# Linear attention of a hybrid layer: both heads of a pair in one step, with one masking product over all three blocks of the scores

### Which function is being tuned?

```python
...
def attention(x, w_qkv, b_qkv, w_out, b_out, omega, quad_nodes, quad_weights):   # 16 heads of 8
    q, k, v = split(x @ w_qkv.T + b_qkv)
    def features(z):
        zn = z / max(norm(z), 1e-12)
        proj = einsum('bhtd,rhdm->rbhtm', zn, omega)              # 2 nodes x 32 features per head
        prf = exp(clip(proj * sqrt(2 s) - s, -20, 20)) / sqrt(32)
        return proj ** 2 / sqrt(32) * prf * sqrt(quad_weights)
    # linear attention with cumulative sums over the tokens: causal, no softmax
    ctx = einsum('bhtf,bhtfd->bhtd', qf, cumsum(kf outer v))
    den = max(einsum('bhtf,bhtf->bht', qf, cumsum(kf)), 1e-6)
    return (ctx / den) @ w_out.T + b_out

def ffn(x, w_gate, w_up, w_down):              # every operand rounded to blocks of 16 FP4 values
    return fp4_linear(silu(fp4_linear(x, w_gate)) * fp4_linear(x, w_up), w_down)

def reference(x, ...):                         # x: 16 sequences x 256 tokens x 128 channels, float32
    x = x + attention(layernorm(x), ...)
    x = x + ffn(layernorm(x), ...)
    x = x + mixer(layernorm(x), ...)           # convolution, selective scan of 16 states, GLU
    x = x + ffn(layernorm(x), ...)
    return x
```

### Which lines change?

- `scores`, `mask` and `context` take both heads of a pair in one call. In `scores` the two heads' matmuls alternate, and the scores of a pair wait for the mask of the whole pair before it. In `context` the heads alternate within each half of the tokens.
- The mask multiplies all three blocks of both heads (2 x 384 columns) by a tile of three blocks: triangle, ones, triangle. GpSimd builds this tile at the start with one more instruction.
- `cross`, ScalarE's copy of the middle block, is gone, with its semaphore. The other semaphores of the attention count pairs instead of heads.
- The order of calls is new on all engines, in the attention and in the stages behind it (FFN, mixer, scans).

```diff
...
 
 
         ident = sb("ident", [P, P])
-        causal = sb("causal", [P, P])
+        causal = sb("causal", [P, 3, P])
         minus_half = sb("minus_half", [P, P])
         plus_half = sb("plus_half", [P, 1])
         wqkv = sb("wqkv", [P, 3 * C])
...
         sq_done = events("a_proj_squared", PAIRS)
         clipped = events("a_exp_clipped", PAIRS)
         feat_done = events("a_features", PAIRS)
-        s_ps = events("a_scores_in_psum", 2 * PAIRS)
-        s_diag_done = events("a_scores_masked", 2 * PAIRS)
-        s_cross_done = events("a_scores_cross", 2 * PAIRS)
-        ctx_ps = events("a_context_in_psum", 2 * PAIRS)
+        s_ps = events("a_scores_in_psum", PAIRS)
+        s_diag_done = events("a_scores_masked", PAIRS)
+        ctx_ps = events("a_context_in_psum", PAIRS)
         den_steps = events("a_denominator_steps", 2)
         ctx_t_done = events("a_context_t", 1)
         ctx_tok_ps = events("a_context_by_token_in_psum", 1)
...
                 pool.wait_ge(built, n)
                 pool.affine_select(out=ident[:], in_=ident[:], compare_op=ALU.not_equal, fill=1.0,
                                    base=0, pattern=[[-1, P]], channel_multiplier=1).then_inc(built, 1)
-                pool.affine_select(out=causal[:], in_=causal[:], compare_op=ALU.is_ge, fill=0.0,
-                                   base=0, pattern=[[1, P]], channel_multiplier=-1).then_inc(built, 1)
+                for k in (0, 2):
+                    pool.affine_select(out=causal[:, k], in_=causal[:, k], compare_op=ALU.is_ge,
+                                       fill=0.0, base=0, pattern=[[1, P]], channel_multiplier=-1
+                                       ).then_inc(built, 1)
 
             def constants_of_features():
...
             deviation_a(1)
             constants_of_features()
             residual_plus_bias(0)
+            residual_plus_bias(1)
             newton_step(0)
             newton_step(1)
-            residual_plus_bias(1)
             clip(1, 0)
             clip(1, 1)
             clip(1, 2)
             clip(1, 3)
             clip(1, 4)
             clip(1, 5)
+            clip(1, 6)
             deviation_f(0, 0)
-            clip(1, 6)
             clip(1, 7)
             hidden_round(0, 0, 1)
+            deviation_f(1, 0)
             deviation_b(0)
-            deviation_f(1, 0)
             hidden_round(1, 0, 1)
             read_out(0, 0)
             read_out(0, 1)
...
                 act.activation(sqf[:, n % SLOT_BUFFERS], bank[:, PROJ_BANKS[n % 2]], ACT.Square
                                ).then_inc(sq_done.sem, 1)
 
-            def cross(b, j, h):
-
-                n, m = PAIRS * b + j, 2 * (PAIRS * b + j) + h
-
-                act.wait_ge(s_ps.sem, m + 1)
-                act.wait_ge(s_diag_done.sem, m + 1)
-                if n >= S_BUFFERS:
-                    act.wait_ge(ctx_ps.sem, m + 1 - 2 * S_BUFFERS)
-                act.activation(s_sb[:, n % S_BUFFERS, h, P:SEQ], bank[:, SCORE_BANK + h, P:SEQ],
-                               ACT.Copy).then_inc(s_cross_done.sem, 1)
-
             def copy_context(b):
-                act.wait_ge(ctx_ps.sem, ctx_ps.at(b, 2 * PAIRS))
+                act.wait_ge(ctx_ps.sem, ctx_ps.at(b, PAIRS))
                 act.activation(ctx_t[:, b], bank[:, CONTEXT_BANK], ACT.Copy).then_inc(
                     ctx_t_done.sem, 1)
...
             copy_ffn_weights()
             features_in(0, 2)
             features_in(0, 3)
-            cross(0, 0, 0)
-            cross(0, 0, 1)
             features_in(0, 4)
-            cross(0, 1, 0)
-            cross(0, 1, 1)
             features_in(0, 5)
-            cross(0, 2, 0)
             features_in(0, 6)
-            cross(0, 2, 1)
-            cross(0, 3, 0)
-            cross(0, 3, 1)
-            cross(0, 4, 0)
-            cross(0, 4, 1)
-            cross(0, 5, 0)
             features_in(0, 7)
-            cross(0, 5, 1)
-            cross(0, 6, 0)
             features_in(1, 0)
-            cross(0, 6, 1)
-            cross(0, 7, 0)
             features_in(1, 1)
-            cross(0, 7, 1)
-            cross(1, 0, 0)
-            copy_context(0)
             features_in(1, 2)
             features_in(1, 3)
-            cross(1, 0, 1)
+            copy_context(0)
             features_in(1, 4)
+            features_in(1, 5)
             copy_att_t(0)
-            cross(1, 1, 0)
-            cross(1, 1, 1)
-            features_in(1, 5)
-            cross(1, 2, 0)
             features_in(1, 6)
             ffn_normalise(0, 0)
-            cross(1, 2, 1)
-            cross(1, 3, 0)
+            features_in(1, 7)
             x_magic(0, 0)
-            cross(1, 3, 1)
-            cross(1, 4, 0)
-            features_in(1, 7)
             copy_xqt(0, 0)
-            cross(1, 4, 1)
-            cross(1, 5, 0)
             ffn_tanh(0, 0, 0)
             ffn_tanh(0, 0, 1)
-            cross(1, 5, 1)
-            cross(1, 6, 0)
             h_magic(0, 0, 0)
+            copy_context(1)
             h_magic(0, 0, 1)
-            cross(1, 6, 1)
-            cross(1, 7, 0)
-            cross(1, 7, 1)
...
                 dve.wait_ge(sq_done.sem, n + 1)
                 if n >= SLOT_BUFFERS:
 
-                    dve.wait_ge(s_ps.sem, 2 * (n + 1 - SLOT_BUFFERS))
+                    dve.wait_ge(s_ps.sem, n + 1 - SLOT_BUFFERS)
                 dve.scalar_tensor_tensor(
                     feat[:, n % SLOT_BUFFERS], expf[:, n % SLOT_BUFFERS], scale_f[:],
                     sqf[:, n % SLOT_BUFFERS], ALU.mult, ALU.mult).then_inc(feat_done.sem, 1)
 
-            def mask(b, j, h):
-
-                n, m = PAIRS * b + j, 2 * (PAIRS * b + j) + h
-                dve.wait_ge(s_ps.sem, m + 1)
+            def mask(b, j):
+
+                n = PAIRS * b + j
+                if n == 0:
+                    dve.wait_ge(built, 9)
+                dve.wait_ge(s_ps.sem, n + 1)
                 if n >= S_BUFFERS:
-                    dve.wait_ge(ctx_ps.sem, m + 1 - 2 * S_BUFFERS)
+                    dve.wait_ge(ctx_ps.sem, n + 1 - S_BUFFERS)
                 dve.tensor_tensor(
-                    s_sb[:, n % S_BUFFERS, h].rearrange("p (k t) -> p k t", t=P)[:, 0:3:2],
-                    bank[:, SCORE_BANK + h, 0:SEQ + P].rearrange("p (k t) -> p k t", t=P)[:, 0:3:2],
-                    causal[:].unsqueeze(1).broadcast_to([P, TILES, P]), ALU.mult
+                    s_sb[:, n % S_BUFFERS],
+                    bank[:, SCORE_BANK:SCORE_BANK + 2, 0:SEQ + P],
+                    causal[:].rearrange("p k t -> p (k t)").unsqueeze(1).broadcast_to(
+                        [P, 2, SEQ + P]), ALU.mult
                 ).then_inc(s_diag_done.sem, 1)
 
             def attention_out(b):
...
             features(0, 0)
             clip(0, 1)
             features(0, 1)
-            mask(0, 0, 0)
             clip(0, 2)
-            mask(0, 0, 1)
+            mask(0, 0)
+            clip(0, 3)
             features(0, 2)
-            clip(0, 3)
             clip(0, 4)
-            mask(0, 1, 0)
-            mask(0, 1, 1)
             features(0, 3)
+            mask(0, 1)
             clip(0, 5)
-            mask(0, 2, 0)
+            mask(0, 2)
             features(0, 4)
-            mask(0, 2, 1)
             clip(0, 6)
-            mask(0, 3, 0)
-            mask(0, 3, 1)
+            mask(0, 3)
             features(0, 5)
-            mask(0, 4, 0)
-            mask(0, 4, 1)
+            mask(0, 4)
+            clip(0, 7)
             features(0, 6)
-            mask(0, 5, 0)
-            mask(0, 5, 1)
-            clip(0, 7)
-            mask(0, 6, 0)
+            mask(0, 5)
             features(0, 7)
-            mask(0, 6, 1)
+            mask(0, 6)
             features(1, 0)
-            mask(0, 7, 0)
-            mask(0, 7, 1)
             features(1, 1)
-            mask(1, 0, 0)
+            mask(0, 7)
+            mask(1, 0)
+            features(1, 2)
+            mask(1, 1)
+            features(1, 3)
             attention_out(0)
-            mask(1, 0, 1)
-            features(1, 2)
-            mask(1, 1, 0)
-            mask(1, 1, 1)
-            features(1, 3)
+            features(1, 4)
+            mask(1, 2)
             add_attention(0)
-            mask(1, 2, 0)
-            features(1, 4)
-            mask(1, 2, 1)
-            mask(1, 3, 0)
+            mask(1, 3)
+            features(1, 5)
             ffn_input_scales(0, 0)
-            mask(1, 3, 1)
+            mask(1, 4)
             ffn_input_round(0, 0)
-            mask(1, 4, 0)
-            features(1, 5)
-            mask(1, 4, 1)
             features(1, 6)
-            mask(1, 5, 0)
+            mask(1, 5)
+            features(1, 7)
             hidden_gate(0, 0, 0)
             hidden_gate(0, 0, 1)
-            mask(1, 5, 1)
-            features(1, 7)
-            mask(1, 6, 0)
+            mask(1, 6)
             hidden_scales(0, 0, 0)
+            mask(1, 7)
             hidden_scales(0, 0, 1)
-            mask(1, 6, 1)
```

(270 more changed lines are left out.)

5 lines of the change are left out of this document (removed).

### What does the profiler show before the change?

The page is one execution under the profiler, slowest core; times in us unless marked ns, Lnnn a source line. Parts: engine busy times, 40 slices in busy tenths (PEclk is TensorE's granted clock), DMA queues, the critical chain, the costliest instruction groups (busy, mean ns, idle before and its releaser), DMA issues.

```text
span 226.3 us, 2299 instructions; the slowest of 8 cores (221.4 to 226.3 us)
## 1 busy us (share of the span) xinstructions
PE 161.4 (71%) x573; PEld 84.4 (37%) x573; DVE 162.0 (72%) x315; ACT 114.9 (51%) x259; POOL 78.7 (35%) x118
## 2 busy tenths in 40 slices
PE   2580299999999996826734678594895877386565
PEld 0230154564555563625313244221221224143344
DVE  6378525655366777245987979999999996559980
ACT  0659358626756522316688638598435460342230
POOL 2713600001225104241006867175757762220700
PEclk9997559999999997695995589969589699858856
DMA  5830000000000000000019940069800000000001
GB/s 99 220 80 0 0 0 0 3 3 0 0 3 1 0 3 0 0 1 0 1 46 150 379 175 0 0 124 295 329 0 0 1 0 0 0 0 0 1 3 46
DMA packets 7679, 11.12 MB, mean 49 GB/s; under 512 B 2537, under 2 KB 5490, under 8 KB 7666
## 3 DMA queue, kind: packets, MB, share of 16 engines
q1 hardware_dynamic: 7122, 10.71, 17.0%
q10 hardware_dynamic: 544, 0.26, 0.4%
HBM read 10.64 MB, written 0.33 MB: 48 GB/s over the span
## 4 chain that ended last, share of the span: by engine, by line
PE 39%; DVE 28%; issue 11%; ACT 10%; DMA 7%; POOL 4%; DVEq 0%; SPq 0%; ACTq 0%; POOLq 0%
PE bank L1595 7%; PE bank L1630 7%; PE bank L1608 6%; DVE state L1306 6%; DVE drive L1295 5%; DMA c_row<-b_and_c_rows 4%; PE bank L1695 3%; PE bank L1739 2%; PE bank L1563 2%; PE bank L1610 2%; DMA xa<-x_dram 2%; DVE ffn_qh_scale L1170 1%; DVE ffn_h L1216 1%; PE bank L1668 1%; ACT ffn_xq L638 1%
## 5 line engine op out<-in xcount | busy, mean ns | idle before, releaser
L1739 PE MATMUL bank<-read,ident 128*128 128x512 f32 x64 | 41.4, 759 | 11.7 <-POOL read L548 10.8
L548 POOL TENSOR_TENSOR read<-state,c_row 128x512 f32<-128x512 f32 x32 | 39.9, 1268 | 21.2 <-DVE state L1306 19.5
L850 ACT ACTIVATE bank<-conv,neg_a 128x255 f32<-128x255 f32 x64 | 27.4, 466 | 22.1 <-DVE state L1306 22.0
L1306 DVE TENSOR_TENSOR_SCAN state<-bank,drive 128x512 f32<-128x512 f32 x32 | 37.3, 1203 | 0.0
L1739 PEld LDWEIGHTS bank<-read,ident 128*128 128x128 f32 x64 | 12.7, 232 | 35.8 <-POOL read L548 28.2
L1141 DVE TENSOR_TENSOR s_sb<-bank,causal 128x256 f32<-128x256 f32 x32 | 13.3, 420 | 14.4 <-PE bank L1610 14.4
L1295 DVE TENSOR_TENSOR drive<-bank,b_row 128x512 f32<-128x512 f32 x32 | 20.2, 673 | 0.8 <-DMA b_row<-b_and_c_rows 0.7
L537 POOL TENSOR_SCALAR expf<-expf 128x512 f32<-128x512 f32 x8 | 4.9, 612 | 43.7 <-ACT expf L695 43.6
L1630 PE MATMUL bank<-s_sb,vext 128*32 128x256 f32 (+1 forms) x128 | 18.1, 349 | 1.9 <-ACT s_sb L708 1.9
L1595 PE MATMUL bank<-znt,omega 128*128 128x512 f32 x32 | 18.4, 683 | 0.2 <-ACT sqf L697 0.2
L708 ACT ACTIVATE s_sb<-bank 128x128 f32<-128x128 f32 x32 | 8.6, 277 | 17.4 <-DVE s_sb L1141 14.3
(11 more groups left out here) (192 smaller groups left out, 288.6 us busy)
## 6 DMA issues: line engine op xcount, KB each, us to landing
b_row<-b_and_c_rows SPq DMA_DIRECT2D x8, 512.0 KB, 9.9
c_row<-b_and_c_rows SPq DMA_DIRECT2D x8, 512.0 KB, 10.1
omega<-omega_t_dram SPq DMA_DIRECT2D x1, 512.0 KB, 6.7
xa<-x_dram ACTq DMA_DIRECT2D x2, 128.0 KB, 3.7
out_dram<-x SPq DMA_DIRECT2D x2, 128.0 KB, 1.8
wqkv<-w_qkv_t_dram SPq DMA_DIRECT2D x1, 192.0 KB
b_row<-w_down_dram SPq DMA_DIRECT2D x1, 176.0 KB, 5.8
b_row<-w_gate_dram SPq DMA_DIRECT2D x1, 128.0 KB, 5.2
```

The source lines that it names most:

```text
L548: pool.tensor_tensor(read[:, m % READ_BUFFERS], state[:, m % STATE_BUFFERS], c_row[:, s].unsqueeze(1).broadcast_to([P, DT, SEQ]), ALU.mult ...
L850: last = act.activation(decay(m)[:, c, 1:], dt[:, b, c, 1:], ACT.Exp, scale=neg_a[:, c, s:s + 1])
L1306: dve.tensor_tensor_scan(state[:, m % STATE_BUFFERS].rearrange("p c t -> p (c t)"), bank[:, FIRST_BANK[b] + m % DECAYS], drive[:, m % DRIV ...
L1739: pe.matmul(bank[:, FIRST_BANK[b] + 3], ident[:], read[:, m % READ_BUFFERS].rearrange("p c t -> p (c t)"), start=(s == 0), stop=(s == STAT ...
```

### What were the times without the change?

| | before |
|---|---|
| time, median of 2 runs | 227.98 us (227.87 to 228.09) |
| time of the profiled execution | 228.04 us |
| span of the profiled execution, slowest core | 226.3 us (cores: 221.4 to 226.3 us) |
| busy TensorE (matmul) | 161.4 us, 71% |
| busy VectorE | 162.0 us, 72% |
| busy ScalarE | 114.9 us, 51% |
| busy GpSimd | 78.7 us, 35% |

### What was predicted before the run?

The prediction took TensorE's slots to bound the attention: 228.0 us, less 8.3 for saved slots, plus 1.5 for waits on the mask, gives about 221; it forecast 221.0 us, between 216.0 and 226.5.

### Did it help?

Change in run time: -1.8%.

| | before | after |
|---|---|---|
| time, median | 227.87 us (13 runs) | 224.43 us (14 runs) |
| ratio to the kernel before, 95% interval | | 0.9818 (0.9793 to 0.9844) |
| profiled execution, time and span | 228.04, 226.3 us | 224.77, 222.7 us |
| busy TensorE | 161.4 us | 150.9 us |
| busy VectorE | 162.0 us | 167.7 us |

The kernel became 1.8% faster; whether by over 2%, which the prediction held most likely, stays open, as the interval reaches 0.979. The ratio is of the runs in the faster of the chip's two states alone (9 of the 14 after the change, median 223.8 us) and the medians are of all runs, so they give 3.4 us, or 1.5%. 221.0 us were forecast, and the time lies inside the range of 216.0 to 226.5.

What follows compares the result with a forecast made beforehand.

Steps and rivals of the forecast that it cites:

- The attention is bound by TensorE slots, and pairs save them: Attention: two heads cost one's TensorE slot; pairs remove 5.2 us of score and 3.1 us of context slots, 8.3 in all.
- The waits for the mask: Attention scores: a pair waits for the previous pair's mask, TensorE idling 0.3 to 0.5 us at places; 1.5 us added.
- The copy by ScalarE counts for nothing, since ScalarE is not the limit: Attention: the 32 copies of ScalarE vanish, but ScalarE was not the limit; no gain was counted.
- The gain reaches the end by the first FFN of sequence 0: After attention: sequence 0's first FFN waits for its attention and the mixer's scan for that FFN, so the gain passes on.
- The scans and the end keep what comes: Scans to the end: the attention's gain should reach the end, 228.0 - 8.3 + 1.5 = about 221 us.
- The way to a slower result: Attention to scan: mask cycle limits all 16 pairs (0.7 us each), TensorE's clock drops, scan delayed; about 233 us, chance 0.08.

### Why was the prediction right, and where it was not?

**The cause.** The median fell by 3.4 us because three parts work together. Two heads side by side take a TensorE slot of one (0.85 us for the scores, 0.78 us for the context), and the mask over three blocks takes the copy by ScalarE out of the way; with both, the last context product comes 7.6 us earlier (81.9 for 89.5 us, mean of 8 cores). The new order of the FFN of sequence 1 and the mixer of sequence 0 turns that into a first scan 6.2 us earlier. The new order of the scans and of what follows then gives back 3.2 us on the traces. With the order of before from the scans on, and all else changed, the kernel took 220.96 us, a ratio of 0.971 to the kernel before, against 0.982 for the whole change. No part that was run without the others gave the gain: the mask alone and the order behind the attention alone came to a ratio of 1.002, the attention with the old order behind it to 0.996. Pairs alone, with the old mask in the old order, were not run.

**The attention is bound by TensorE slots, and pairs save them: right, but both sizes were too small.** The forecast took 8.3 us off for slots and put 1.5 us on for waits, 6.8 us net; measured were 7.6 us at the last context. From the first score product to the last context, the traces have scores and contexts on TensorE for 26.5 us after the change and 36.6 before, 10.1 us less, and TensorE idle for 4.9 us instead of 2.1, 2.8 more (means of 8 cores; an instruction counts up to the start of the next). The call list before has 21 context slots, not about 20. The first scores also start 1.6 us later (34.2 for 32.6 us). So that 6.8 and 7.6 lie close together is in part luck. The mask over three blocks alone, with single heads, left the last context at 89.2 us and the time at a ratio of 1.002, which fits slots as the limit there. The Trainium skill, in "TensorEngine Tiling (Array Packing)" under Tiling Modes, says that different tiles of the array can load weights and multiply in parallel. The traces agree: in the kernel before, 0.63 us for the first score products of one head, 0.64 us for those of two.

**The waits for the mask: the place was off.** 1.5 us were put on for scores that wait for the mask of the pair before. On the slowest core scores wait 0.6 us in all; contexts wait 2.7 us for their own mask, which at 0.953 us is a little longer than the 0.92 us estimated.

**The copy by ScalarE counts for nothing, since ScalarE is not the limit: wrong.** It holds for single heads. With pairs, TensorE has room and the chain of scores, mask, copy and next scores shows: with the old mask and the copies put back into the changed kernel, TensorE waited 6.0 us for the copies, the last context came at 85.2 us, and the ratio was 0.999.

**The gain reaches the end by the first FFN of sequence 0: wrong.** That FFN's result came only 2.3 us earlier, because the attention of sequence 0 itself was hardly earlier: its result was added to the residual at 64.9 us, before at 65.6 (mean of 8 cores). The new call list of TensorE has five projections of sequence 1 ahead of the last context of sequence 0, where it had two, and a projection takes 1.05 us. The saving shows in sequence 1 instead, whose attention was added at 89.0 us, before at 94.6. So its FFN input was ready before the mixer of sequence 0, and TensorE no longer had to stop for it ahead of the product that the scans wait for. Its granted clock was also back at 1.00 for the projection to z of that mixer (1.03 us on every core; 1.91 us at 0.50 with the old order). That needs the new order. With the changed attention and the order of before behind it, the first scan started 2.0 us earlier and the ratio was 0.996; with the new order behind the old attention, the first scan moved by 0.3 us and the ratio was 1.002; with both it was 6.2 us.

**The scans and the end keep what comes: wrong.** The forecast had no term for the new order there. In the changed kernel ten drives, the products that feed the scans, are followed at once by the scan that reads them, and each costs 0.18 us more than in groups of two or three; first to last scan took 64.6 us instead of 62.4, and the rest 39.1 instead of 38.1. VectorE's old order alone brought the scans back to 63.3 us but a ratio of 0.991; VectorE then waited 1.7 to 3.8 us behind the last scan for the output of sequence 0, which TensorE's new order has behind a later state sum. The old order on all engines brought 62.7 and 38.5 us. By time that order costs 1.1%, some 2.4 us: most of the way from the 221.0 us forecast to the 224.4 measured. Which call costs the 0.9 us behind the last scan (39.0 for 38.1 us on cores with like granted clock) is open. That the kernel with the old order from the scans on took almost exactly the 221.0 us forecast is luck too, as the gain came by sequence 1 and not by the path forecast.

**The way to a slower result did not come.** TensorE's granted clock between 40 and 80 us stayed at 1.00 on every core, and the waits came to 2.8 us and not to 0.7 us for each of 16 pairs. By its own terms that case was 232 us, not 233.

### What carries over to other kernels?

When one stage is made shorter, look for what else stood in the way of the next one: here 7.6 us saved in the attention were worth 2 us at the first scan with the old order of calls and 6.2 us with an order that used them. Ask too whether the shorter stage ends earlier for the work that waits for it: the saving of both sequences showed almost only at the end of the second. An order of calls that came with a change has a price of its own, and it is found by putting the old order back stage by stage, on all engines at once, since a half-restored order can make one engine wait for another (here up to 3.8 us). An engine that is not the limit can still lie in a chain that becomes the limit when the full engine gets room.

### What did the runs show that was not expected?

On VectorE an operation of about 0.67 us that does not need the one before it starts about 0.08 us before that one ends (three drives in 1.78 us), and one that reads the result of the one before it, and waits for its semaphore, starts 0.08 us or more after its end. For the pair of drive and scan that made 1.89 us instead of 1.71.

The merged mask is also cheap for its size: 0.42 us for 256 columns of one head in the kernel before, 0.552 us for 384 columns with the mask over three blocks alone, 0.953 us for 768 columns of two heads.
